# Cross-attention and a quantised FFN on one core: the drain's order, the periods of searches and biases, and the form of relu's output changed

### What is the reference?

```python
def reference(x, ctx, Wc, bc, W1, b1, W2, b2, s_act1, s_act2):
    # x (16, 128, 256), ctx (16, 128, 64): 16 heads of 16 columns, in 4 groups that share keys and values
    q, k, v = heads(layernorm(x)), groups(ctx), groups(ctx)
    x = x + softmax(q @ k.T / 4) @ v @ Wc.T + bc
    y = layernorm(x)
    y_q  = clip(round(y / s1), -8, 7) * s1
    W1_q, W2_q = 4-bit whole numbers times sw1 = max|W1| / 7, sw2 = max|W2| / 7
    b1_q = clip(round(b1 / (s1 * sw1)), -2**31, 2**31 - 1) * (s1 * sw1)      # b2_q likewise, with s2 * sw2
    h    = y_q @ W1_q.T + b1_q                                               # 1024 columns
    h_q  = clip(round(relu(h) / s2), 0, 15) * s2
    return x + h_q @ W2_q.T + b2_q
```

### What was edited?

Three things are changed. Relu now writes `HF` as 16-bit unsigned whole numbers, `quantise` cuts them at 15 into a bfloat16 `HM` with no offset, and the column sums, their total and the array of ones are gone. The biases are split: b1 (8 columns) in period 5, ahead of the weights' last step, b2 (256 columns) in periods 8 and 9; the weights' last step on GpSimd runs in periods 5 to 8, the additions of bc in periods 1 to 3, and two more absolute maxima stand ahead in period 2. In the drain the attention of batches 14 and 15 stands ahead of the outputs of batches 5 to 7, the third turn of Y goes into period 15, the last turn stands one output later, and the corrections of batches 12 to 15 stand behind the last layernorm.

```diff
-        HF = sb("HF", [128, 4, TG], f32)
-        HM = sb("HM", [128, 2, NF, TG], f32)
+        HF = sb("HF", [128, 4, TG], u16)
+        HM = sb("HM", [128, 2, NF, TG], bf16)
...
-        CORRECT.update({p: (p - 4,) for p in range(14, NB + 4)})
-        BIAS = {6: range(0, 4), 7: range(4, 9)}
-        ADDS = {1: range(0, 4), 2: range(4, 8), 3: range(8, 12), 4: range(12, 16)}
+        CORRECT.update({14: (10,), 15: (11,), NB + 3: range(12, NB)})
+        WHOLE = {5: [(0, 0), (0, 1), (0, 2)], 6: [(0, 3)], 7: [(1, 0), (1, 1)], 8: [(1, 2), (1, 3)]}
+        BIAS1 = {5: range(0, 8)}
+        BIAS2 = {8: range(0, 3), 9: range(3, 7)}
+        ADDS = {1: range(0, 4), 2: range(4, 10), 3: range(10, 16)}
...
# POOL
-                for w, c in SCALE.get(p, ()):
+                biases(0, BIAS1.get(p, ()), B12[:, 0:NF], TB[:, 0:NF], bias1_steps)
+                for w, c in WHOLE.get(p, ()):
                     w_int(w, c)
-                biases(BIAS.get(p, ()))
+                biases(1, BIAS2.get(p, ()), B12[:, NF:], TB[:, NF:], bias2_steps)
...
# DVE
-            def total():
-                dve.wait_ge(cs_done, 1)
-                dve.wait_ge(bias_steps, 8)
-                vec.scalar_tensor_tensor(out=TOT[:, :], in0=P_PJ[:, 0:D], scalar=-HOFF, in1=B12[:, NF:],
-                                         op0=ALU.mult, op1=ALU.add).then_inc(tot_done, 1)
...
-                vec.tensor_scalar(HM[:, place, f:f + n, at], HF[:, i % 4:i % 4 + n, 0:size(k) * S], UMAX, HMAGIC,
+                vec.tensor_scalar(HM[:, place, f:f + n, at], HF[:, i % 4:i % 4 + n, 0:size(k) * S], UMAX, 0.0,
                                   ALU.min, ALU.add).then_inc(hm_done, n)
...
-                    for w, c in SEARCH[p][:3]:
+                    for w, c in SEARCH[p][:5]:
                         abs_max(w, c)
...
             quantise(14)
             divide(13)
             result(4)
+            quantise(16)
+            divide(14)
             add_x(13)
             aggr2(13)
-            quantise(16)
-            divide(14)
-            result(5)
             quantise(18)
+            divide(15)
             add_x(14)
             aggr2(14)
-            divide(15)
             quantise(20)
-            result(6)
+            result(5)
             add_x(15)
             aggr2(15)
             quantise(22)
+            result(6)
             result(7)
...
# ACT
-                    act.wait_ge(bias_steps, 9)
+                    act.wait_ge(bias1_steps, 8)
...
+                if p == NB - 1:
+                    turned(2)
...
# PE
-                if (p, j) == (2, 0):
+                if j == 0 and p in (2, 3):
                     maxima(p, j)
                     exponents(p, j)
...
+                if p == NB - 1:
+                    turn(2)
...
-                if p == 9:
-                    column_sums(p)
 
             last_exponents(14)
             attend(13, 4)
-            turn(2)
             hidden(16)
+            hidden(17)
             whole(4, 14)
-            project(13)
-            hidden(17)
             last_exponents(15)
             attend(14, 5)
             hidden(18)
             hidden(19)
-            whole(5, 15)
+            project(13)
+            hidden(20)
+            attend(15, 5)
+            hidden(21)
             project(14)
-            hidden(20)
-            attend(15, 6)
+            hidden(22)
+            hidden(23)
+            whole(5, 16)
+            project(15)
+            whole(6, 0)
             turn(3)
-            hidden(21)
-            whole(6, 0)
-            hidden(22)
-            project(15)
-            hidden(23)
             whole(7, 0)
             for k in (8, 9):
                 hidden(2 * k + 8)
                 hidden(2 * k + 9)
                 whole(k, 0)
+            hidden(28)
+            hidden(29)
+            whole(10, 0)
             turn(4)
...
```

More of the change, by code:

```diff
@@ L6, in xattn_ffn @@
 def xattn_ffn(nc, x, kt, kp, v1, wct, bc, w1t, b1, w2t, b2, s_act1, s_act2, out):
-    f32, bf16 = mybir.dt.float32, mybir.dt.bfloat16
+    f32, bf16, u16 = mybir.dt.float32, mybir.dt.bfloat16, mybir.dt.uint16
     ALU, ACT, AX = mybir.AluOpType, mybir.ActivationFunctionType, mybir.AxisListType
@@ L25, in xattn_ffn @@
     MAGIC = 1.5 * 2.0 ** 23
-    YOFF, HOFF = 192.0, 128.0
-    YMAGIC, HMAGIC = MAGIC + 0x4340, MAGIC + 0x4300
+    YOFF = 192.0
+    YMAGIC = MAGIC + 0x4340
     QMAX, QMIN, UMAX = 7.0, -8.0, 15.0
@@ L103, in xattn_ffn @@
         W2T = sb("W2T", [128, NF, D], bf16)
-        ONES = sb("ONES", [128, 128], bf16)
-        TOT = sb("TOT", [128, D], f32)
         COR = sb("COR", [128, D], f32)
@@ L161, in xattn_ffn @@
         scales, wm_done, wq_done, warm_done = sem("scales"), sem("wm_done"), sem("wq_done"), sem("warm_done")
-        cs_done, tot_done, cor_done, bias_steps = sem("cs_done"), sem("tot_done"), sem("cor_done"), sem("bias_steps")
-        ones_ready, amx_zeroed = sem("ones_ready"), sem("amx_zeroed")
+        cor_done = sem("cor_done")
+        bias1_steps, bias2_steps = sem("bias1_steps"), sem("bias2_steps")
+        amx_zeroed = sem("amx_zeroed")
         sent = [sem("sent0"), sem("sent1")]
@@ L366, in norm1, with biases @@
                                    ALU.add, ALU.mult).then_inc(q_done, 1)
-            def biases(steps):
-                B, T, B1, B2 = B12[:, :], TB[:, :], B12[:, 0:NF], B12[:, NF:]
+            def biases(n, steps, B, T, done):
                 for k in steps:
@@ L374, in biases @@
                         pool.wait_ge(scales, 5)
-                        pool.tensor_tensor(B1, B1, SC[:, RSS:RSS + 1].to_broadcast(list(B1.shape)), ALU.mult).then_inc(bias_steps, 1)
+                        pool.tensor_tensor(B, B, SC[:, RSS + n:RSS + n + 1].to_broadcast(list(B.shape)), ALU.mult).then_inc(done, 1)
                     if k == 1:
-                        pool.tensor_tensor(B2, B2, SC[:, RSS + 1:RSS + 2].to_broadcast(list(B2.shape)), ALU.mult).then_inc(bias_steps, 1)
+                        pool.tensor_scalar(T, B, IMAX, -IMAX, ALU.min, ALU.max).then_inc(done, 1)
@@ L378, in biases @@
                     if k == 2:
-                        pool.tensor_scalar(T, B, IMAX, -IMAX, ALU.min, ALU.max).then_inc(bias_steps, 1)
+                        pool.tensor_tensor(B, B, T, ALU.subtract).then_inc(done, 1)
                     if k == 3:
-                        pool.tensor_tensor(B, B, T, ALU.subtract).then_inc(bias_steps, 1)
+                        pool.tensor_scalar(T, T, MAGIC, 1.0, ALU.add, ALU.mult).then_inc(done, 1)
                     if k == 4:
-                        pool.tensor_scalar(T, T, MAGIC, 1.0, ALU.add, ALU.mult).then_inc(bias_steps, 1)
+                        pool.tensor_scalar(T, T, -MAGIC, 1.0, ALU.add, ALU.mult).then_inc(done, 1)
@@ L384, in biases @@
                     if k == 5:
-                        pool.tensor_scalar(T, T, -MAGIC, 1.0, ALU.add, ALU.mult).then_inc(bias_steps, 1)
+                        pool.tensor_tensor(B, B, T, ALU.add).then_inc(done, 1)
                     if k == 6:
-                        pool.tensor_tensor(B, B, T, ALU.add).then_inc(bias_steps, 1)
+                        pool.tensor_scalar(B, B, 2.0 ** 31, -2.0 ** 31, ALU.min, ALU.max).then_inc(done, 1)
                     if k == 7:
-                        pool.tensor_scalar(B, B, 2.0 ** 31, -2.0 ** 31, ALU.min, ALU.max).then_inc(bias_steps, 1)
@@ L390, in biases @@
-                    if k == 8:
                         pool.wait_ge(ch_done, 1)
-                        pool.tensor_tensor(B1, B1, SC[:, CH:CH + 1].to_broadcast(list(B1.shape)), ALU.mult).then_inc(bias_steps, 1)
-                    pool.wait_ge(bias_steps, k + 1)
+                        pool.tensor_tensor(B, B, SC[:, CH:CH + 1].to_broadcast(list(B.shape)), ALU.mult).then_inc(done, 1)
+                    pool.wait_ge(done, k + 1)
             def correction():
-                pool.wait_ge(tot_done, 1)
@@ L398, in correction @@
-                pool.tensor_scalar(COR[:, :], TOT[:, :], SC[:, SS + 1:SS + 2], 0.0, ALU.mult, ALU.add).then_inc(cor_done, 1)
+                pool.tensor_scalar(COR[:, :], B12[:, NF:], SC[:, SS + 1:SS + 2], 0.0, ALU.mult, ALU.add).then_inc(cor_done, 1)
                 pool.wait_ge(cor_done, 1)
@@ L440, in _ @@
             pool.memset(AMX[:, :], 0.0).then_inc(amx_zeroed, 1)
-            pool.memset(ONES[:, :], 1.0).then_inc(ones_ready, 1)
             for p in range(NB + 4):
@@ L610, in _ @@
                     quantise(LAST_PAIR[p])
-                for w, c in SEARCH.get(p, ())[3 if p == 2 else 0:]:
+                for w, c in SEARCH.get(p, ())[5 if p == 2 else 0:]:
                     abs_max(w, c)
@@ L618, in _ @@
                     one_over_scales()
-                if p == 9:
-                    total()
             quantise(14)
@@ L645, in _ @@
             quantise(32)
+            result(12)
             quantise(34)
-            result(12)
-            for i in range(36, NG * NF):
-                quantise(i, 1)
+            quantise(36)
```

(55 more changed lines are left out.)

### What did one profiled run look like?

How to read it: one execution, slowest core, us unless ns; L and a number is a source line. 1 busy time by engine, 2 the same in 40 slices (tenths; PEclk the granted TensorE clock), 3 DMA queues, 4 the chain that set the end, 5 groups by cost and what they waited for, 6 DMA issues and landing times.

```text
span 138.2 us, 3231 instructions
## 1 busy us (share of the span) xinstructions
PE 123.0 (89%) x1028; PEld 72.2 (52%) x1028; DVE 112.1 (81%) x229; ACT 88.3 (64%) x156; POOL 94.8 (69%) x198
## 2 busy tenths in 40 slices
PE   7999789979988898998996999999996999979680
PEld 2477354737556474535462764737442544667460
DVE  4478869999999998889799998999998488873353
ACT  4143476848697977778493485656777586557660
POOL 3569665779988889888898989855648392891000
PEclk9999999999999999999999999999999999999999
DMA  4897965443314040000000001010101101121213
GB/s 105 243 262 264 304 169 218 101 79 103 87 69 132 28 152 12 14 7 15 11 10 14 17 7 55 13 51 7 53 14 49 44 0 38 40 78 40 76 38 114
DMA packets 9888, 10.82 MB, mean 78 GB/s; under 512 B 3728, under 2 KB 7568, under 8 KB 9872
## 3 DMA queue, kind: packets, MB, share of 16 engines
q1 hardware_dynamic: 7692, 8.13, 19.6%
q10 hardware_dynamic: 2180, 2.50, 6.2%
HBM read 7.87 MB, written 2.10 MB: 72 GB/s over the span
## 4 chain that ended last, share of the span: by engine, by line
PE 36%; DVE 23%; POOL 20%; issue 10%; ACT 4%; DMA 2%; SPq 1%; DVEq 1%; POOLq 1%; ACTq 0%
DVE NMAX L525 11%; PE P_S L822 6%; PE P_PJ L901 4%; PE P_AT L888 4%; PE P_PJ L984 3%; PE P_H L935 3%; PE P_AT L945 3%; PE P_S L945 3%; PE P_S L810 2%; POOL YA L425 2%; DVE AS L548 2%; PE P_S L816 2%; DMA QT<-NMT 2%; POOL X L459 2%; PE P_QT L935 2%
## 5 line engine op out<-in xcount | busy, mean ns | idle before, releaser
L662 ACT ACTIVATE PR<-P_S 128x1024 f32<-128x1024 f32 x32 | 32.7, 1021 | 17.4 <-PE P_S L822 17.3
L525 DVE TENSOR_REDUCE NMAX<-P_S 128x8 f32<-128x1024 f32 x32 | 38.8, 1212 | 4.9 <-PE P_S L810 3.4
L822 PE MATMUL P_S<-QT,KT 32*128 32x512 f32 x128 | 33.8, 636 | 5.1 <-DVE NMAX L525 4.1
L700 ACT ACTIVATE HF<-P_H,B,SC 128x512 f32<-128x512 f32 (+1 forms) x24 | 17.0, 707 | 11.1 <-PE P_H L935 9.4
L567 DVE TENSOR_SCALAR HM<-HF 128x1024 f32<-128x1024 f32 (+2 forms) x22 | 11.8, 545 | 9.0 <-ACT HF L700 5.1
L810 PE MATMUL P_S<-KT,QT 32*128 32x128 f32 x256 | 18.6, 282 | 0.2 <-ACT QT L668 0.2
L822 PEld LDWEIGHTS P_S<-QT,KT 32*128 32x128 f32 x128 | 9.4, 183 | 17.5 <-issue 16.4
L816 PE MATMUL P_S<-KP,QT 32*128 32x256 f32 x128 | 18.1, 400 | 0.0
L901 PE MATMUL P_PJ<-WCT,ONT 128*128 128x256 f32 x64 | 17.2, 392 | 0.7 <-DVE ONT L558 0.5
L888 PE MATMUL P_AT<-PR,V 128*32 128x512 f32 x128 | 17.0, 604 | 0.3 <-ACT HF L700 0.3
L810 PEld LDWEIGHTS P_S<-KT,QT 32*128 32x128 f32 x256 | 15.7, 186 | 2.6 <-issue 1.6
(11 more groups left out here) (105 smaller groups left out, 221.0 us busy)
## 6 DMA issues: line engine op xcount, KB each, us to landing
out_x<-X SPq DMA_DIRECT2D x16, 128.0 KB, 1.8
X<-in_x SPq DMA_DIRECT2D x3, 512.0 KB, 5.0
W1R<-in_w1t ACTq DMA_DIRECT2D x2, 512.0 KB, 7.1
W2R<-in_w2t ACTq DMA_DIRECT2D x2, 512.0 KB, 5.0
KP<-in_kp SPq DMA_DIRECT2D x2, 512.0 KB, 3.8
QT<-NMT SPq DMA_DIRECT2D x63, 2.0 KB
V<-in_v SPq DMA_DIRECT2D x2, 256.0 KB, 4.1
KT<-in_kt SPq DMA_DIRECT2D x1, 512.0 KB, 3.8
```

Source lines behind the costliest of these rows:

```text
L525: vec.tensor_reduce(NMAX[:, b % 2, 2 * HG * j:2 * HG * (j + 1)].rearrange("p (g h) -> p g h", h=HG), P_S[:, 2 * j:2 * j + 2, :].rearrange( ...
L662: sc.activation(PR[:, b % 2, 2 * j:2 * j + 2, :], P_S[:, 2 * j:2 * j + 2, :], ACT.Exp).then_inc(pr_done, 1)
L700: sc.activation(HF[:, i % 4, 0:size(i // NF) * S], h_bank(i), ACT.Relu, bias=B12[:, f:f + 1], scale=SC[:, CH:CH + 1]).then_inc(relu_done, 1)
L822: return mm(P_S[:, g, :], KT[rows, b, :], QT[rows, b % RING, :, :].rearrange("p h s -> p (h s)"), start=True, stop=True, tile_position=(32 ...
```

### How long did it take before?

| what | value |
|---|---|
| time, median of 3 runs | 139.67 us (139.22 to 139.83) |
| the profiled execution's own time, and its span | 139.96 us, 138.2 us |
| busy share PE / DVE / ACT / POOL | 89% / 81% / 64% / 69% |
| granted TensorE clock | 1.000 over the whole span |
| 50 to 60 us, busy in 10 us: PE / DVE / ACT / POOL | 8.87 / 8.30 / 8.40 / 8.81 us |
| 80 to 90 us, the same | 10.00 / 9.28 / 6.69 / 9.07 us |
| 125 to 130 us, busy in 5 us | 3.78 / 2.16 / 3.73 / 0.00 us |

### What happened to the run time?

New time over old: 0.9549, so faster.

The changed kernel takes 134.28 us in the median of six runs beside 139.39 us before, 5.1 us less. Three of the six, the traced one of 135.94 us among them, were about 2 us slower than the other three (133.1 to 133.4 us), so each ratio in this document compares the faster runs alone, while each median is over all of them. The ratio is 0.9549 (0.9522 to 0.9576): 139.39 x 0.0451 = 6.3 us less.

A forecast was written before the change was run, and what follows sets the result against it. Pace was taken as set by GpSimd up to 58 us, by TensorE and VectorE from 60 to 105 us, then by waits in the drain. Gains of 1.3, 1.5 and 1.7 us sum to 4.5 us: 135.2 us, range 132.4 to 138.2.

The forecast's parts named there:

- One of the three terms: Drain: third turn moved into period 15, last projection earlier, last layernorm some 2 us sooner; counted as 1.7 us.
- the second: 60 to 105 us, TensorE and VectorE alternating in the chain: column sums gone and quantise faster, counted as 1.5 us.
- the first: Up to 58 us, GpSimd's chain to the first relu: 3 us less there, counted as 1.3 us as VectorE is almost full.
- a wait of 1.21 us for the third turn of Y: Drain: moving the third group's turn into period 15 takes away a TensorE wait of 1.21 us.
- one output and one turn that no longer stand ahead of the last projection: Drain: the last projection comes ahead of one output (0.9 us) and a turn (0.3 us).
- The split: 60 to 105 us: column sums 1.03 us of the chain, quantise 2 us at 0.26 us per large one; 1.5 us counted together.
- The estimate of 0.3 us for a step on eight columns: Ahead of the first relu on GpSimd: some six added bias steps on eight columns, put at 0.3 us each.
- What was feared: Periods 8, 9 and drain: b2 and W2 delay GpSimd's layernorms, quantise gains nothing, exponentials stall TensorE; 140.8 us, slower 0.08.

### Why the prediction held, and which of its terms was too small

The prediction was 135.2 us, with a range from 132.4 to 138.2 us; the change brought 6.3 us where the forecast was 4.5 us. The direction and its grounds were right. One of the three terms was far too small, the second came out near its size through another mechanism, which is luck, and the first is about right but not proved.

**The main cause is the new order of the drain, about 3.5 of the 6.3 us.** Put alone into the kernel before, it took the time from 139.6 to 136.2 us (ratio 0.9746, 3.1 to 3.9 us less). In the traces the stretch from the issue of the last batch's maxima in SyncE's queue of transfers to the end is 33.3 us with the old order and 29.6 us with the new one, in the changed kernel and in the kernel before with the new drain alike. With the old drain put back into the changed kernel the time rose by 4.6 us to 138.4 us; 2.9 us of that lie in this stretch, and ahead of it a transfer landed 1.8 us late in the trace. The prediction gave the drain 1.7 us: a wait of 1.21 us for the third turn of Y, and one output and one turn that no longer stand ahead of the last projection. These are real: in the trace after, the wait is gone. The term was too small because it ended where the last layernorm starts and gave no value to the order behind that point. With the second half of the drain alone put back, the kernel took 137.1 us, 3.1 us more (1.9 to 4.3), and its trace puts 2.0 us of that behind the addition of batch 15's x, where the order differs; what the prediction did price then comes to about 1 us of the 2.9 us. Before, TensorE waited there for GpSimd's layernorm (0.78 us) and then for relu and quantise in turn, since the products between those hops ran out: it stood 1.31 of the last 9.92 us. The new order puts an output in front of the last turn and spreads the quarters of the outputs of batches 12 to 15 between the last hidden tiles, and TensorE stands 0.16 of 7.47 us. The page before had the sign of it: TensorE was busy for 3.78 and GpSimd for 0.00 of the 5 us from 125 to 130 us, so no engine was full there and the order itself set the time.

**Periods 9 to 15 were said to be held by TensorE and VectorE, and to give 1.5 us.** The size was near: with 32-bit tiles and the column sums put back the kernel took 2.3 us more (1.2 to 3.5). The split was not: without the column sums only 0.6 us of that are left, with an interval that holds zero (0.3 us less to 1.5 us more), although quantise did become 0.25 us faster in each of twelve large operations. The mechanism that the prediction did not see is SyncE's queue. For every batch it issues four transfers of the maxima and four shifts of QT, and then waits for the last shift to land: 6.2 us a batch. With one more small transfer a batch the changed kernel took 6.7 us more, and the kernel before 3.2 us more. So the queue sets the pace of these periods after the change, and had some slack before. From the maxima of batch 9 to the last maxima of batch 15 both traces take 41.3 us, and VectorE, busy for 37.9 us of it instead of 38.9, only waits longer; in the changed kernel's trace one shift landed 1.5 us late in this stretch. With the drain at 3.5 us some 2.8 us are left for all that stands ahead of it. The trace shows 0.4 us of them (the last maxima are issued at 104.52 instead of 104.91 us), so how the rest comes about is in part argued, and no run took a transfer out of this queue, which would test it from the other side.

**Up to 58 us the biases ahead of the first relu were taken for the limit, with 1.3 us to gain.** In the trace the first relu starts 0.8 us and the maxima of batch 9 start 1.1 us sooner, and the relu's wait is now for TensorE. With the old periods put back the kernel took 0.8 us more, but the interval holds zero. The estimate of 0.3 us for a step on eight columns was right: in the trace after they start 0.29 us apart, though there are eight of them and not six.

**What was feared did not come.** The steps of b2 and the two W2 pieces in periods 8 and 9 hold nothing up: GpSimd is not in the chain of waits from 57 us to the end.

The three parts cost 4.6, 0.8 and 2.3 us when put back one at a time, 7.7 us in all, more than the 6.3 us that they bring together; the drain brings 3.5 us alone and costs 4.6 us to lose. The intervals are wide enough for part of that difference, and shifts that landed 1.4 to 1.8 us late in the traces with the old drain and with the column sums may be another part. Whether the parts help each other was not settled.

### What carries over to other kernels?

In a drain where all engines are partly idle, follow the chain of waits to the last instruction: where it hops from engine to engine, look for independent work of the busiest engine that can stand between the hops, and price the order up to the very end, not up to the last step that is moved. Before counting a faster operation on a busy engine, look for a loop beside it: a queue that issues small transfers and waits for their landing can hold the pace with no engine shown as full, and one more transfer in it tells how tightly. Where 16-bit whole numbers let a correction go as well as a wider format, measure the two apart: the faster operation alone may bring next to nothing.

### What did the runs show of the hardware?

Quantise from 16-bit to 16-bit took 0.43 us for 1024 columns and 0.29 us for 512 in the usual case, as in these lines of the timeline of the changed kernel; single ones took up to 0.86 us, and the mean of the seven with 512 columns is 405 ns.

```profile
113.00 0.43 DVE L557 TENSOR_SCALAR HM<-HF 128x1024 bf16<-128x1024 uint16 x1
...
126.57 0.29 DVE L557 TENSOR_SCALAR HM<-HF 128x512 bf16<-128x512 uint16 x1
```

That is 140 ns for 512 columns where 32 bit took 262 ns (688 - 426), and about the same 150 to 164 ns fixed. The Trainium skill, on the page "VectorE: DVE Perf Modes", section "The perf-mode tier table (the rule you actually need)", has this kind of operation in SBUF at four results a cycle in bfloat16 and two in 32-bit floating point. The trace agrees, here with unsigned 16-bit whole numbers as input: the part that goes with the columns nearly halved, from 262 to 140 ns.

An issue of a 2 KB or 16 KB transfer took SyncE's queue 0.52 to 0.64 us, and a shift of 16 KB within SBUF took about 1.8 us to land from its issue. That landing is not steady: in the run with the old drain one shift took 3.65 us, and the step of that batch grew from 6.26 to 8.06 us. Single shifts of 3.0 to 4.0 us stand in the trace of every kernel here, at different batches; what delays them is not known.
